# A mixture of experts on one core: 40 sparse tiles instead of 32, block results scattered to their tokens, dense tiles first and in 64x64 matmul tiles

## The diff under test

ST goes from 32 to 40, so 40 tiles are sparse, 16 dense, and there are 168 blocks. Every row carries a third number beside its two weights: the place of its token and image in the output. GpSimd stores each block's results there by two indirect transfers (empty rows go to spare rows). All dense tiles precede the blocks; after the blocks the rows of each sparse tile come back by one plain transfer per tile, and are turned and added. The dense matmuls are cut into 64x64 tiles (input halves by output halves); the two halves of an output land in two PSUM banks, which VectorE joins. In an earlier stage, the stores of the gated rows use two queues and no longer write a second copy of the first and last pair.

```diff
-ST = 32
+ST = 40
...
-ROWW = C + 2
+ROWW = C + 3
+SPARE = 4 * 2 * P
...
-    Z = dram("scr_gated", [NT + 2 * KT, 4 * HALF, TW])
+    Z = dram("scr_gated", [NT, 4 * HALF, TW])
...
-    YS = dram("scr_sorted_out", [NB * BT, C])
+    YS = dram("scr_moe_out", [SPARE + ST * GW * SUB * 2, C])
...
+                def store(engine, h):
+                    for k in range(KT):
+                        engine.wait_ge(gated, 4 * (k + 1))
+                        engine.dma_start(Z.rearrange("(f h k) c w -> h k c f w", h=2, k=KT)[h, k],
+                                         z[C * h:C * h + C, :, k, :]).then_inc(stored, 16)
...
 # GpSimd, the blocks
                     for n in range(NB):
+                        pool.wait_ge(row_to_done, n + 1)
                         pool.wait_ge(yo_done, 2 * n + 2)
-                        pool.dma_start(YS.rearrange("(n p s) c -> n p (s c)", p=P, s=2)[n],
-                                       yo[:, n % 2].rearrange("p s c -> p (s c)")).then_inc(y_out[n % 2], 16)
-                    for b in range(2):
-                        pool.wait_ge(y_out[b], 16 * NB // 2)
-                    for k in range(ST):
-                        wait(pool, turned, k - 3)
-                        for g in range(SUB * 2):
-                            i = SUB * 2 * k + g
-                            pool.indirect_dma_start(gathered(k)[:, C * g:C * g + C], None, YS,
-                                                    bass.IndirectOffsetOnAxis(pos[:, i:i + 1], 0)).then_inc(got[k % 4], 16)
+                        for h in range(2):
+                            pool.indirect_dma_start(YS, bass.IndirectOffsetOnAxis(row_to[:, n % 4, h:h + 1], 0),
+                                                    yo[:, n % 4, h], None).then_inc(y_out[n % 4], 16)
...
 # SyncE (even tiles) and ScalarE (odd tiles), after the blocks
+            def load_sum(engine, k):
+                wait(engine, turned, k - 3)
+                engine.dma_start(gathered(k), YS[SPARE + GW * SUB * 2 * k:SPARE + GW * SUB * 2 * (k + 1)]
+                                 .rearrange("(p g) c -> p (g c)", p=GW)).then_inc(tk_in[k % 4], 16)
...
 # TensorE, up
-                        for a in range(2):
-                            rows_of = slice(C * a, C * a + C)
-                            mm = pe.matmul(hp[:, s % 2, a, 0:TW], w1[rows_of, s * P:(s + 1) * P], S[rows_of, b, :],
-                                           start=True, stop=True)
+                        for j in range(2):
+                            for a in range(2):
+                                rows_of, half = slice(C * a, C * a + C), slice(C * j, C * j + C)
+                                at = s * P + C * j
+                                mm = pe.matmul(hp[half, s % 2, a, 0:TW], w1[rows_of, at:at + C], S[rows_of, b, :],
+                                               start=True, stop=True)
...
 # TensorE, downs
-                                wait(pe, weighted, E * (2 * u + b) + e - 1)
+                                wait(pe, joined, E * (2 * u + b) + e)
                             for a in range(2):
-                                mm = pe.matmul(yp[C * a:C * a + C, e % 2, 0:TW], w2[:, e, c, :], hs[:, s % (2 * CH0), a, :],
-                                               start=(c == 0), stop=(c == CH0 - 1))
+                                for r in range(2):
+                                    half = slice(C * r, C * r + C)
+                                    mm = pe.matmul(yp[C * a:C * a + C, r, 0:TW], w2[half, e, c, :],
+                                                   hs[half, s % (2 * CH0), a, :],
+                                                   start=(c == 0), stop=(c == CH0 - 1))
...
 # VectorE, per expert
-                            dve.scalar_tensor_tensor(out=pr[:, e % 2], in0=yp[:, e % 2, 0:TW], scalar=b2[:, e:e + 1],
-                                                     in1=WB[:, b, e, :], op0=ALU.add, op1=ALU.mult).then_inc(weighted, 1)
+                            wait(dve, weighted, E * n + e)
+                            dve.tensor_scalar(both[:], yp[:, 0, 0:TW], b2[:, e:e + 1], None, ALU.add).then_inc(halved, 1)
+                            dve.wait_ge(halved, E * n + e + 1)
+                            dve.tensor_tensor(both[:], yp[:, 1, 0:TW], both[:], ALU.add).then_inc(joined, 1)
+                            dve.wait_ge(joined, E * n + e + 1)
+                            wait(dve, summed, E * n + e - 1)
+                            dve.tensor_tensor(pr[:, e % 2], both[:], WB[:, b, e, :], ALU.mult).then_inc(weighted, 1)
...
 # the order of the stages, VectorE as the example
-                    dense_before(dve, body)
+                    for u in units(dve, NU - 2):
+                        body(u)
+                    body(NU - 2, top2=False)
+                    body(NU - 1, top2=False)
+                    dve.wait_ge(summed, E * 2 * NU)
                     keep_tokens(0, 0)
                     keep_tokens(1, 1)
                     every_block(dve, step)
-                    for u in range(D1, NU):
-                        body(u, u + 2 < NU)
-                    add_back(ST - 1)
+                    for g in range(ST):
+                        add_back(g)
```

More of the change, by code:

```diff
@@ L422, in build @@
             with nc.Block() as block:
-                def pair_rows(j):
-                    return z[C * (j % 2):C * (j % 2) + C, j // 2]
+                def store(engine, h):
[3 more added lines that the diff above has]
+                                         z[C * h:C * h + C, :, k, :]).then_inc(stored, 16)
                 @block.sync
                 def _(sp):
[L429 to L437, removed]
+                    store(sp, 0)
+                    sp.wait_ge(stored, 16 * 2 * KT)
                 @block.vector
@@ L478, in _ @@
                         act.activation(gt[0:used, i], gps[0:used, i, 0:TW], ACT.Tanh, bias=gb[0:used]).then_inc(tanhed, 1)
+                    store(act, 1)
         gates.close()
@@ L483, in build @@
         pos = sbuf(moe0, "position", [GW, ST * SUB * 2], I32)
-        pw = sbuf(moe0, "pair_weights", [GW, ST * SUB * 2, 2])
-        hs = sbuf(moe0, "hidden", [P, 2 * CH0, 2, TW])
+        pw = sbuf(moe0, "pair_weights", [GW, ST * SUB * 2, 3])
+        hs = sbuf(moe0, "hidden", [P, 2 * CH0 + 1, 2, TW])
         onehot = hs[0:GW].rearrange("p k a w -> p (k a w)").bitcast(BF16)\
@@ L509, in send @@
                 at = ROWW * im + C
-                pool.tensor_copy(rows_[:, :, at:at + 2],
+                pool.tensor_copy(rows_[:, :, at:at + 3],
                                  pw[:, 16 * j:16 * j + 16, :].rearrange("p (q i) v -> p q i v", i=2)[:, :, im])\
@@ L573, in build, with runs, parts, loaded_by @@
             total_of = dps[0:GW, NCH * NPR:NCH * NPR + NPR]
+            def runs(first):
+                m = first % NT
+                k = min(4, NT - m)
+                return [(0, m, k)] if k == 4 else [(0, m, k), (k, 0, 4 - k)]
+            def parts(n, left, right):
+                return ((C, n, 0, (0, 4 * HALF)), (0, n, 1, left), (HALF, n - KT, 1, right),
+                        (2 * HALF, n + KT, 0, left), (3 * HALF, n, 0, right))
+            def loaded_by(n):
+                return sum(16 * len(runs(first)) for g in range(n // 4 % 2 * 4, n + 1, 8)
+                           for first in (g, g, g - KT, g + KT, g))
             with nc.Block() as block:
@@ L578, in load @@
                     def load(n, b):
-                        def gated(tile_of, a, c0, c1):
-                            return Z[tile_of:tile_of + 4, 2 * HALF * a + c0:2 * HALF * a + c1].rearrange("k c w -> c k w")
                         left, right = (0, HALF), (HALF, 2 * HALF)
[L585 to L589, removed]
+                        for at, first, a, (c0, c1) in parts(n, left, right):
+                            for i, m, k in runs(first):
+                                sp.dma_start(win[at:at + c1 - c0, b, i:i + k], Z[m:m + k, 2 * HALF * a + c0:2 * HALF * a + c1]
+                                             .rearrange("k c w -> c k w")).then_inc(z_in[b], 16)
                     sp.dma_start(sel[:], A["shift_sel"]).then_inc(consts, 16)
@@ L595, in _ @@
                     sp.dma_start(code_of[:], A["pair_code"].partition_broadcast(GW)).then_inc(consts, 16)
+                    sp.dma_start(gaps[:], A["row_id"]).then_inc(consts, 16)
                     sp.dma_start(before[:], A["before"]).then_inc(consts, 16)
@@ L632, in _ @@
                     fetch_stored(0)
+                    pool.wait_ge(prepared, E + 2)
                     for j in range(EARLY):
@@ L638, in _ @@
                 def _(pe):
-                    pe.wait_ge(consts, 96)
+                    pe.wait_ge(consts, 112)
                     def shift(n):
                         if n % 4 == 0:
-                            pe.wait_ge(z_in[n // 4 % 2], 80 * (n // 8 + 1))
+                            pe.wait_ge(z_in[n // 4 % 2], loaded_by(n))
```

(87 more changed lines are left out.)

21 lines of the change are left out of this document (8 added, 13 removed).

## What the kernel has to compute

```python
def _L0_ffn_ref(x, Wg, bg, W1, b1, W2, b2):
    xf = x.reshape(-1, D)
    gate_logits = xf @ Wg + bg
    top_w, top_i = jax.lax.top_k(gate_logits, 2)
    top_w = jax.nn.softmax(top_w, axis=-1)
    w_dense = jnp.sum(jax.nn.one_hot(top_i, E) * top_w[..., None], axis=1)
    for e in range(E):
        h = gelu(xf @ W1[e] + b1[e])
        out = out + w_dense[:, e:e + 1] * (h @ W2[e] + b2[e])
...
x = x + _L0_conv_ref(_ln_c(x), ...)        # gated shift along the images
t = t + _L0_ffn_ref(_ln_t(t), ...)
x = x + _L1_conv_ref(_ln_c(x), ...)        # 3x3 convolution
t = t + _L1_ffn_ref(_ln_t(t), ...)         # routed per image
```

## Baseline

| what | us |
|---|---|
| median of 3 runs (2328.31 to 2334.66) | 2334.19 |
| the profiled execution's own time | 2330.48 |
| its span | 2328.6 |
| TensorE busy in the span | 2074.6 (89%) |
| VectorE busy | 1430.4 (61%) |
| ScalarE busy | 1329.6 (57%) |
| GpSimd busy | 944.8 (41%) |

### Profiler output for the unedited kernel

The page is one execution under the profiler, slowest core; times in us unless marked ns, Lnnn a source line. Parts: engine busy times, 40 slices in busy tenths (PEclk is TensorE's granted clock), DMA queues, the critical chain, the costliest instruction groups (busy, mean ns, idle before and its releaser), DMA issues. The chain is left out here.

```text
span 2328.6 us, 38739 instructions
## 1 busy us (share of the span) xinstructions
PE 2074.6 (89%) x11032; PEld 1040.7 (45%) x11032; DVE 1430.4 (61%) x3114; ACT 1329.6 (57%) x2442; POOL 944.8 (41%) x989
## 2 busy tenths in 40 slices
PE   8965677776999999999999999999699999669996
PEld 4432344343333334555555333333388887523332
DVE  7962488984444445666666434444378788638888
ACT  6740344323555555777777545555366666458885
POOL 3430000034777772111111577777266666312122
PEclk9986899867999999999999999999799999889998
DMA  7765444424544556555555334443001010123431
GB/s 230 229 141 140 103 102 98 105 61 135 132 120 113 120 130 148 142 138 141 139 138 141 72 69 96 98 106 80 13 32 41 36 39 36 40 70 117 119 110 66
DMA packets 170192, 243.63 MB, mean 105 GB/s; under 512 B 54844, under 2 KB 140965, under 8 KB 166885
## 3 DMA queue, kind: packets, MB, share of 16 engines
q1 hardware_dynamic: 138612, 195.25, 33.0%
q0 software_dynamic: 22912, 32.61, 5.8%
q10 hardware_dynamic: 8560, 14.47, 2.1%
HBM read 157.98 MB, written 77.82 MB: 101 GB/s over the span
## 5 line engine op out<-in xcount | busy, mean ns | idle before, releaser
L1280 ACT ACTIVATE hidden<-hidden_psum,b 128x896 f32<-128x896 f32 x384 | 366.2, 1004 | 305.4 <-PE hidden_psum L1150 304.0
L1338 DVE SCALAR_TENSOR_TENSOR weighted<-y_psum,b,w_bc 128x448 f32<-128x448 f32 x192 | 131.2, 683 | 388.6 <-PE y_psum L1165 375.3
L1150 PE MATMUL hidden_psum<-tokens,w 64*128 64x448 f32 x1536 | 345.6, 569 | 15.0 <-DMA b<-in_b 11.7
L1165 PE MATMUL y_psum<-hidden,w 128*64 128x448 f32 x1536 | 332.6, 555 | 1.6 <-DVE weighted L1338 1.6
L209 ACT ACTIVATE ln_r<-ln_var,eps 128x448 f32<-128x448 f32 x224 | 142.4, 636 | 314.3 <-PE ln_var L198 189.0
L518 POOL DMA_INDIRECT scr_sorted<-moved_rows,position x256 | 259.6, 1014 | 77.7 <-issue 73.1
L1069 POOL DMA_INDIRECT moved_rows<-scr_sorted_out,position x256 | 251.8, 984 | 79.8 <-issue 77.1
L1293 ACT ACTIVATE hidden<-hidden_psum,block_weights 128x256 f32<-128x256 f32 x560 | 220.0, 475 | 91.5 <-PE hidden_psum L1214 91.4
L169 PE MATMUL ln_xc<-X,centre 128*128 128x448 f32 (+1 forms) x448 | 222.7, 581 | 18.5 <-DVE xn L230 7.3
L1150 PEld LDWEIGHTS hidden_psum<-tokens,w 64*128 64x128 f32 x1536 | 133.6, 188 | 197.5 <-ACT hidden L1280 100.5
L220 DVE SCALAR_TENSOR_TENSOR ln_q<-ln_var,ln_rr 128x448 f32<-128x448 f32 x224 | 139.0, 621 | 126.5 <-ACT ln_rr L215 125.1
(11 more groups left out here) (201 smaller groups left out, 3253.8 us busy)
## 6 DMA issues: line engine op xcount, KB each, us to landing
w_bc<-scr_wtok SPq DMA_DIRECT2D x48, 896.0 KB
block_weights<-in_pair_w SPq DMA_DIRECT2D x140, 258.5 KB, 2.8
scr_xn<-xn SPq DMA_DIRECT2D x80, 224.0 KB, 1.9
out<-out_tile SPq DMA_DIRECT2D x56, 224.0 KB, 2.4
X<-in_x ACTq DMA_DIRECT2D x13, 896.0 KB, 6.2
tokens_plus_y<-scr_xn SPq DMA_DIRECT2D x49, 224.0 KB, 2.6
scr_sorted<-zero SPq DMA_DIRECT2D x56, 165.0 KB, 4.3
block_rows<-scr_sorted SPq DMA_DIRECT2D x140, 66.0 KB, 2.5
```

The costliest lines, as they stand in the source:

```text
L1150: mm = pe.matmul(hp[:, s % 2, a, 0:TW], w1[rows_of, s * P:(s + 1) * P], S[rows_of, b, :], start=True, stop=True)
L1165: mm = pe.matmul(yp[C * a:C * a + C, e % 2, 0:TW], w2[:, e, c, :], hs[:, s % (2 * CH0), a, :], start=(c == 0), stop=(c == CH0 - 1))
L1280: act.activation(hs[:, k % (2 * CH0)], hp[:, k % 2, :, 0:TW], ACT.Gelu, bias=b1[:, e, c:c + 1])\
```

## A guess before measuring

GpSimd's sends were to bind the start of the blocks at about 1015 us; 487 us of blocks and 50 us of sums end the stage near 1555 instead of 1655, giving 2240 us, range 2195 to 2305.

## Timing with the edit

The kernel now needs 4.8% less time.

The changed kernel takes 2222.38 us (median of 4 runs, 2220.85 to 2223.3) against 2331.25 us (median of 4, with one run more than before): ratio 0.9524, 95% interval 0.9502 to 0.9547. It is 109 us faster; the forecast was 2240 us.

The account below looks back on a forecast made before the run.

Parts of the forecast that it names:

- Dense tiles for blocks: In the dense and block stretches: eight dense tiles go, about 230 us; 168 blocks instead of 140 cost about 82 us.
- The quadrants: In the dense matmuls: sixteen 64x64 instructions, four at a time, leave streaming no shorter than eight instructions in 1.77 us.
- the turn between the two shapes: In the dense tiles: only this goes, some 0.2 us per expert, so 16 dense tiles need about 415 us.
- The step that failed: In the dense tiles: 0.2 us less per expert, with VectorE's four passes near 3 us, just under TensorE.
- The sends: Before the blocks: 304 GpSimd sends from near 560 us, 1.48 us each, 450 us, start the blocks about 1015 us.
- The blocks, the tail, the rest: After the sends: blocks 487 us at 2.9 us each, then sums 50 us; elsewhere little changes, gated stores save a few us.
- my last sum: For the whole kernel: the stage ends near 1555 instead of 1655 us, little changes elsewhere, giving 2240 us.
- The strongest way to slower: In the dense tiles: quadrants run only two at a time, 6.7 us per expert, time about 2600 us; slower 0.07.

## Afterwards

### Why the prediction was right in sum, and where a term was off

**Main cause.** The kernel is 109 us faster because eight of its 56 tiles left the dense path, and because the extra indirect transfers of the sparse path found room beside TensorE's work. The two only work together. With 40 sparse tiles alone the kernel took 2563.44 us, 232 us more than before. With everything but the 40 tiles it took 2328.98 us, ratio 0.9993 (0.9982 to 1.0005). With all of the change but the scattered stores, the block results stored in order and gathered by GpSimd afterwards, it took 2572.98 us, the gathers alone 403 us of them. By stretches: the dense work fell from 688 to 443 us, the blocks rose from 407 to 489, and 53 us of last stores and sums now stand alone, with 3 us more in the rest: -245 + 82 + 53 + 3 = -107 us, the difference of the two spans. Not tried apart was the new order of the stages with the scattered stores; with 40 sparse tiles in the old order TensorE was nearly idle for 180 us before the blocks. Nor was the shorter store stage of the gated rows, which began the next stage 14.7 us sooner, put back alone.

**Dense tiles for blocks.** I put eight dense tiles at 230 us and 28 more blocks at 82 us. The blocks rose by 82 us. In the dense work, 24 tiles at 28.7 us became 16 at 27.7, so eight tiles carried 229 us, and the other 16 us came from the 16 that are left. Both terms were right.

**The quadrants.** I said that sixteen 64x64 instructions would take no longer than eight larger ones, and that the turn between the two shapes would go. The traces have both: with the old tiles in the changed kernel an expert takes 1.70 us from its up step to its down step and 1.66 us to the next up step, 3.36 in all; with 64x64 tiles and no join to wait for, 3.00 us. The Trainium skill, "TensorEngine Tiling (Array Packing)", Tiling Modes, Key Properties, says that a change of tiling mode drains TensorE, and that different tiles run their matmuls in parallel. The traces agree with both; the two turns cost 0.36 us together.

**The step that failed.** I took 0.2 us per expert off for the turn, and had VectorE "just under TensorE" by the sum of its four passes, near 3 us (they take 2.54). The sum was not what counted. The two output halves share one pair of PSUM banks, so a down step waits until VectorE has read both halves of the expert before. From the start of the up step between them this takes 1.76 us (two passes of 0.68 and 0.62 us and the hand-overs), and the up step hides 1.5 us of it. When VectorE read one bank only and no join was left, the expert fell from 3.28 to 3.00 us. So the wait gave back 0.28 of the 0.36 us.

The 0.08 us that remain in each of 128 experts were mostly lost again. From the first dense matmul to the first of the blocks it took 442.7 us, against 444.7 with the old tiles. Some 4 us went at the start, where the weights come late and TensorE cannot run an expert ahead with a single pair of banks, and some 3 at the end, where nothing is left beside the last joins. With the old tiles in the changed kernel the time was 2222.15 us against 2222.38: the 64x64 tiles are worth nothing measurable here.

I put the dense work at 415 us, and it took 443. An expert of 3.36 us less my 0.2 is 3.16, and 128 of them are 404 us; at 3.28 us they are 420, and the two ends took 23 us where I had left 11. My own 27.9 us per tile, less 0.2 us per expert, gives 421 and not 415.

**The sends.** I had them bind the start of the blocks: from 560 us on, at 1.48 us each, 450 us, so that the blocks began at 1015 us. They resumed at 549 us and took 1.42 us each (430 us from the first to the last of 304), and the last ended at 980.8 us, some 30 us sooner than I had it. The dense work, at 1000.5 us, set the start of the blocks. So I named the wrong wait, and it was luck that the start was only 15 us off: the dense work was 28 us too short in my sum, which did not show because the sends were too long.

I had raised the price of a send because VectorE's passes double. But the two passes of the join each read an operand from PSUM, and sends that began during them took 0.93 to 0.97 us. Only the product and the addition hold a send back, and only when it begins during them or, in part of the cases, just before: it then takes what is left of the pass and 0.8 us more, 1.39 us beside 0.57 us of the product. The Trainium skill, "GPSIMD Engine Reference", Specifications, says that GpSimd shares its SBUF interfaces with VectorE, with contention where a VectorE instruction has two SBUF inputs. The trace agrees: all 54 sends of over 1.1 us began during such a pass or at most 0.2 us before one.

There was little slack. When VectorE read only one of the two output banks, an expert took 3.00 us and the dense work ended 40 us sooner, but the last send began at 990.5 us, TensorE waited 35 us and began the blocks at half its clock, and the whole took 2223.07 us.

**The blocks, the tail, the rest.** I put the blocks at 487 us, and they took 489 with two stores of 0.97 us and 0.30 us of idle each in 2.9 us. I put the sums at 50 us with their start, and they took 53; the stage ended at 1543 us and not at 1555. The ranking grew by some 16 us (the dense work of the changed kernel starts at 541.6 us with 32 sparse tiles and at 557.8 with 40), where I had put 11, but the shorter store stage before it, which I had put at a few us, gave 14.7 back. Of the 18 us between 2240 and 2222, 12 are the end of this stage. The other 6 are in my last sum: 100 us off 2334 are 2234, and not 2240.

**The strongest way to slower** was that only two quadrants run at a time, 6.7 us per expert. They run four at a time.

### What to carry to other kernels

When work moves from one path to another, price it on every engine and ask beside what each part can run: here neither the cheaper path nor the new transfers gave anything alone, and together they gave 109 us. If faster matmul tiles spread an output over more PSUM banks, count the chain from the last matmul of one output to the release of its banks, not the consumer's busy time. And before shortening a stage, look at what ends just ahead of it on the other engines: 40 us off the dense work gained nothing, because the sends ended only then, and the few us that were won went again while TensorE ran the first blocks at half its clock.

### What the runs showed of the hardware that I had not expected

- An indirect transfer costs GpSimd nearly the same each way: 0.93 us for a gather of 112 rows, 0.94 for a send of 112 rows, 0.97 for a store of 128 rows, with 0.30 us of idle between.
- The turns between 64x128 and 128x64 tiles cost 0.36 us per pair of turns, 12% of the 3.00 us that the matmuls of one expert need.
- A VectorE pass with two SBUF inputs that runs when GpSimd begins a send holds it until the pass is near its end: the send takes what is left of the pass and about 0.8 us (1.01 us with 0.19 us left, 1.39 us with 0.57). Around the start of the pass it is held or not; a pass that begins 0.3 us after the send costs nothing, and neither does one that reads PSUM and at most one SBUF operand (0.93 to 0.97 us).
- The faster an expert went, the longer GpSimd waited for the rows that it fetches: 1.2 us in all at 3.36 us per expert, 8.6 us at 3.28, 20.8 us at 3.00. That the 896 KB weight loads of the dense work slow its fetches is likely, but was not tried.
- After 35 us of idleness TensorE's granted clock was 0.50 from 995 to 1000 us and 0.54 from there to 1005 us, while it was busy for 8 of these 10 us. From 1005 to 1010 us it was 1.00.
- With GpSimd alone at its gathers, TensorE's granted clock was 0.50 over 403 us, its lower level of 1.2 GHz; it had been busy for 40 us of them. After the last sums the changed kernel's remaining stretch, 678 us with a granted clock of 0.94, was as long as in the kernel whose gathers took 403 us. There 53 us of sums, at a clock of 0.52, stand before it, so a low clock of 403 us left no more cost behind it than one of 53 us.
